# Bias and root of the degree as a 65th contraction row in the second graph convolution, with four aggregate buffers

## What was changed

The weights of the second convolution get a copy with 65 rows, the last of which is the bias. In the pass n = 1 the root of the degree is loaded into partition 64 of the aggregate's buffer instead of a tile of its own, and one matmul of 65 rows stands in place of two. In all four passes the aggregates lie in four buffers instead of two, and the scan waits for the product of two groups earlier than before. The other three passes keep their two matmuls.

```diff
+        c.w2_bias = sb("w2_bias", [HID2 + 1, HID2])
-        c.l2_row, c.l3_row1, c.l3_row2 = (sb(n, [P, D]) for n in ("l2_row", "l3_row1", "l3_row2"))
+        c.l2_row = sb("l2_row", [P, HID2])
+        c.l3_row1, c.l3_row2 = (sb(n, [P, D]) for n in ("l3_row1", "l3_row2"))
...
+        loads.append((c.w2_bias[0:HID2, :], a["L2_gnn_W2"]))
+        loads.append((c.w2_bias[HID2:HID2 + 1, :], a["L2_gnn_b2"].rearrange("(o n) -> o n", o=1)))
-        on_all(a["L2_gnn_b2"], c.l2_row[:, HID2:D], HID2)
...
+    own_bias = n == 1
...
-        degree = sb("degree", [1, GROUP])
-        agg, y = (sb(m, [P, GROUP], slots=2) for m in ("agg", "y"))
+        agg, y = sb("agg", [P, GROUP]), sb("y", [P, GROUP], slots=2)
+        degree = [x[wide:wide + 1, :] for x in agg] if own_bias else [x[:, :] for x in sb("degree", [1, GROUP])]
...
-                        pe.matmul(b_product[0:out_wide, :], c.gcn_w[n][:, :], agg[s][0:wide, :], start=True, stop=False)
-                        pe.matmul(b_product[0:out_wide, :], bias_row, degree[m][0:1, :], start=False, stop=True)\
-                          .then_inc(S["product"], 1)
+                        if own_bias:
+                            last = pe.matmul(b_product[0:out_wide, :], c.w2_bias[:, :], agg[m][0:wide + 1, :], start=True, stop=True)
+                        else:
+                            pe.matmul(b_product[0:out_wide, :], c.gcn_w[n][:, :], agg[m][0:wide, :], start=True, stop=False)
+                            last = pe.matmul(b_product[0:out_wide, :], bias_row, degree[m], start=False, stop=True)
+                        last.then_inc(S["product"], 1)
...
-                        wait_from(dve, S["product"], g - 1)
+                        wait_from(dve, S["product"], g - 3)
                         wait_from(dve, S["agg"], g)
-                        dve.tensor_tensor_scan(agg[s][0:wide, flow], mask[u][0:wide, flow], b_agg[0:wide, flow],
-                                               0.0 if begin else agg[1 - s][0:wide, entry],
+                        dve.tensor_tensor_scan(agg[u][0:wide, flow], mask[u][0:wide, flow], b_agg[0:wide, flow],
+                                               0.0 if begin else agg[(u - 1) % 4][0:wide, entry],
```

More of the change, by code:

```diff
@@ L1310, in gcn_pass @@
     norm_lag = 2
-    bias_row = (c.l2_row[0:1, 0:HID2], c.l2_row[0:1, HID2:D], c.l3_row1[0:1, :], c.l3_row2[0:1, :])[n]
+    own_bias = n == 1
+    bias_row = (c.l2_row[0:1, :], None, c.l3_row1[0:1, :], c.l3_row2[0:1, :])[n]
     root_degree = r.rdeg2 if weighted else r.rdeg3
@@ L1373, in step @@
                         wait_alone(sp, S["passed"], S["product"], g - 3)
-                        sp.dma_start(degree[s][:, :], root_degree[bass.ds(at(g) * GROUP, GROUP)].rearrange("(o n) -> o n", o=1))\
+                        sp.dma_start(degree[s], root_degree[bass.ds(at(g) * GROUP, GROUP)].rearrange("(o n) -> o n", o=1))\
                           .then_inc(S["degree_in"][s], 16)
```

## The program it belongs to

```python
def _gcn_conv(h, W, b, src, dst, norm, n_nodes):
    h = h @ W
    msg = h[src] * norm[:, None]
    out = jax.ops.segment_sum(msg, dst, num_segments=n_nodes)
    return out + b
...
x1 = relu(_gcn_conv(x, W1, b1, src, dst, norm, n))     # 128 -> 64
x2 = relu(_gcn_conv(x1, W2, b2, src, dst, norm, n))    # 64 -> 64
return concatenate([x1, x2], axis=1)
...
x = _layernorm(x + L2(x, edge_index, edge_weight, ...))
```

## Baseline

| what | value |
| --- | --- |
| median of 3 runs | 9394.54 us (9392.67 to 9396.32) |
| the profiled execution | 9391.69 us, its span 9389.7 us |
| TensorE, VectorE, ScalarE, GpSimd busy, share of the span | 82%, 67%, 45%, 62% |
| n = 1: scaled and summed into `both`, first to last | 7022.6 to 7704.5 us |
| n = 1, 7010 to 7220 us (210.00 us): busy TensorE, VectorE, ScalarE, GpSimd | 164.86, 170.89, 60.52, 138.23 us |
| granted TensorE clock, same stretch | 0.50 |
| granted TensorE clock, 7720 to 8400 us (n = 2) | 0.96 |

### One profiled run, no edit

How to read it: one execution, slowest core, us unless ns; L and a number is a source line. 1 busy time by engine, 2 the same in 40 slices (tenths; PEclk the granted TensorE clock), 3 DMA queues, 4 the chain that set the end, 5 groups by cost and what they waited for, 6 DMA issues and landing times. The chain is left out here.

```text
span 9389.7 us, 143164 instructions
## 1 busy us (share of the span) xinstructions
PE 7707.5 (82%) x26311; PEld 4179.4 (45%) x26311; DVE 6266.7 (67%) x18740; ACT 4198.3 (45%) x8828; POOL 5860.0 (62%) x6603
## 2 busy tenths in 40 slices
PE   4555567999989999999899999979987779975554
PEld 3445553444444444444566666644432225542222
DVE  5777772222244445666799999978988878875555
ACT  3666664444434444555444454445543335530000
POOL 4877777777744444444455555548866546657777
PEclk7666668999999999999867776769985559985555
DMA  3333334555545554555222222227777768863332
GB/s 84 96 93 99 102 97 120 146 146 146 146 141 153 151 151 139 152 153 154 82 74 77 74 76 75 73 76 225 231 203 187 185 176 269 270 208 103 105 103 85
DMA packets 1505118, 1273.63 MB, mean 136 GB/s; under 512 B 318039, under 2 KB 1216596, under 8 KB 1504988
## 3 DMA queue, kind: packets, MB, share of 16 engines
q1 hardware_dynamic: 1349164, 1034.55, 36.4%
q0 software_dynamic: 150528, 236.27, 11.0%
q10 hardware_dynamic: 5296, 1.42, 0.1%
HBM read 751.78 MB, written 529.56 MB: 136 GB/s over the span
## 5 line engine op out<-in xcount | busy, mean ns | idle before, releaser
L1075 POOL DMA_INDIRECT conv_src_rows<-t_h,conv_at_src x784 | 806.7, 1029 | 305.9 <-issue 190.0
L1580 ACT ACTIVATE gcn_y<-bank 64x512 f32<-64x512 f32 (+1 forms) x392 | 232.7, 594 | 1369.5 <-PE bank L1517 1369.5
L713 PE MATMUL bank<-wskip,node_x1T 128*128 128x128 f32 x784 | 303.8, 491 | 523.3 <-ACT node_x1T L743 523.3
L1212 ACT ACTIVATE conv_phi<-bank,phi_b 128x512 f32<-128x512 f32 x588 | 404.0, 687 | 656.1 <-PE bank L1150 656.1
L1268 DVE SCALAR_TENSOR_TENSOR conv_hT<-bank,proj_b,conv_convT 128x512 f32<-128x512 f32 x98 | 73.6, 751 | 846.2 <-ACT conv_convT L1226 846.2
L1502 PE MATMUL bank<-ident,gcn_summed 128*128 128x128 f32 (+1 forms) x1568 | 338.0, 356 | 360.9 <-DVE gcn_summed L1622 353.8
L1149 PE MATMUL bank<-conv_srcT,w_src 128*128 128x512 f32 x1176 | 607.7, 599 | 5.2 <-ACT conv_srcT L1187 3.9
L1150 PE MATMUL bank<-conv_ownT,w_own 128*128 128x512 f32 x1176 | 604.4, 596 | 0.0
L1517 PE MATMUL bank<-gcn_degree,l_row 1*64 1x512 f32 (+1 forms) x784 | 589.6, 841 | 0.0
L1516 PE MATMUL bank<-gcn_agg,gcn_w 128*128 128x512 f32 (+2 forms) x784 | 581.0, 833 | 0.0
L653 POOL DMA_INDIRECT t_place<-node_stage,node_stage_row x392 | 468.2, 1194 | 155.6 <-issue 107.1
(11 more groups left out here) (327 smaller groups left out, 20863.5 us busy)
## 6 DMA issues: line engine op xcount, KB each, us to landing
conv_inv<-inv_count SPq DMA_DIRECT2D x294, 256.0 KB
t_h<-node_h_rows SPq DMA_DIRECT2D x196, 256.0 KB
t_h<-conv_rows SPq DMA_DIRECT2D x196, 256.0 KB, 3.3
gcn_mask<-same_next SPq DMA_DIRECT2D x392, 128.0 KB
gcn_res_rows<-t_x SPq DMA_DIRECT2D x196, 256.0 KB, 2.9
node_x_rows<-x SPq DMA_DIRECT2D x98, 256.0 KB, 3.4
t_x<-node_x_rows SPq DMA_DIRECT2D x98, 256.0 KB
t_x2s<-node_x_rows SPq DMA_DIRECT2D x98, 256.0 KB
```

Of the source, the lines that this page charges most:

```text
L1075: pool.indirect_dma_start(rows_[:, j * D:(j + 1) * D], None, table[:, :], bass.IndirectOffsetOnAxis(ap=index[:, j:j + 1], axis=0))\
```

## Expected

The prediction took VectorE, the engine nearest its limit, to bound the second convolution's step at 6.59 us. A gain of 43 us, less 3 us for the loop's turn, gave 9354 us, range 9342 to 9376.

## Timing with the edit

The kernel now needs 0.51% less time.

| | before | after |
| --- | --- | --- |
| median | 9394.54 us (9392.67 to 9396.32, 5 runs) | 9346.26 us (9343.35 to 9351.83, 5 runs) |
| ratio to the kernel before | | 0.9949, 95% interval 0.9935 to 0.9964 |
| span of the profiled execution | 9389.7 us | 9344.1 us |
| granted clock in the second convolution | 0.50 | 0.50 |

A forecast was written before the change was run, and what follows sets the result against it.

The forecast's parts named there:

- Only the wait is gained: Second convolution: taking out the 1.96 us bias product gains only VectorE's waits, (7.03 - 6.59) x 97 = 43 us.
- VectorE's step when nothing holds it: Second convolution: VectorE's own step of 6.59 us is what is left of a group's 7.03 us.
- The four buffers: Aggregate buffers: the wait they loosen ended no idle time of VectorE in the second convolution, so they gain nothing.
- the turn of the loop: Loop of the second convolution: its turn takes an estimated 3 us off the 43 us gain.
- The other side: Third convolution: clock held at 0.50 for some 100 us longer costs about 50 us, kernel 9405 us; chance of slower 0.02.
- a 65th row is free: Second convolution's matmul: a 65th row adds no pass, so eviction and root come nearly 2 us earlier.

## Review

### Why the prediction was right

**The main cause.** With the bias as a second product of 1.96 us, ScalarE could evict only after it. Working in order, ScalarE then came too late to the square root that VectorE needs for its reciprocal, and VectorE, the engine nearest its limit, waited for it 51 times, 36.8 us in all. In the kernel after that wait is 0.0 us, a group takes 6.60 instead of 7.03 us, and the second convolution 640.5 instead of 681.9 us; the kernel went from 9394.54 to 9346.26 us. With the product alone left out of the kernel before, and its two aggregate buffers as they were, the stage took 640.5 us too. That shows the cause.

**Only the wait is gained, not the product's time.** The prediction said that of the 1.96 us taken from TensorE's chain only VectorE's waits come back, 40 us instead of 1.96 x 98 = 192 us. The stage became 41.4 us shorter; the waits on record make up 36.8 us of that, and the other 4.6 us are not accounted for line by line. With the bias product cut to half of its columns, 0.85 us shorter, the kernel already took 9352.49 us. The kernel gained 48 us, and the 7 us beyond the stage are no merit of the prediction: 3.5 us lie ahead of the stage and are taken for scatter, and the kernel before itself had a median of 9391.92 us in 15 later runs. The measured 9346.26 us lies 8 us below the forecast of 9354 us.

**VectorE is what is left.** The prediction took VectorE's step when nothing holds it, 6.59 us, as the new floor, and a group now takes 6.60 us. With one VectorE instruction of 0.39 us left out of the kernel after, a group took 6.18 us and the kernel 9308.15 us.

**The four buffers.** The prediction gave the two more aggregate buffers nothing, because the wait that they loosen ended no idle time of VectorE. With the four buffers alone the ratio to before was 0.9998 (0.9988 to 1.0007).

**Where the floor was luck.** The prediction set all 97 steps at 6.59 us and took 3 us off the gain for the turn of the loop, an estimate that it worked out from no row; no run shows it. The code runs 84 of the steps in a loop, four a turn, and the others one by one before and behind it. The timelines (start in us, duration in us, instruction) show how long steps take, from one scaling of the gathered rows to the next. First four steps of the kernel before, from the first line to the second:

```profile
7199.79 0.39 DVE L1616 TENSOR_TENSOR gcn_src_scaled<-gcn_src_rows,e_w 128x256 f32<-128x256 f32 x1
...
7228.35 0.39 DVE L1616 TENSOR_TENSOR gcn_src_scaled<-gcn_src_rows,e_w 128x256 f32<-128x256 f32 x1
```

Then the kernel after: one step ahead of the loop (the first two lines) and four steps of the loop (from the third line to the last):

```profile
7065.13 0.39 DVE L1623 TENSOR_TENSOR gcn_src_scaled<-gcn_src_rows,e_w 128x256 f32<-128x256 f32 x1
...
7071.06 0.39 DVE L1623 TENSOR_TENSOR gcn_src_scaled<-gcn_src_rows,e_w 128x256 f32<-128x256 f32 x1
...
7205.31 0.39 DVE L1623 TENSOR_TENSOR gcn_src_scaled<-gcn_src_rows,e_w 128x256 f32<-128x256 f32 x1
...
7211.89 0.39 DVE L1623 TENSOR_TENSOR gcn_src_scaled<-gcn_src_rows,e_w 128x256 f32<-128x256 f32 x1
...
7219.09 0.39 DVE L1623 TENSOR_TENSOR gcn_src_scaled<-gcn_src_rows,e_w 128x256 f32<-128x256 f32 x1
...
7232.26 0.39 DVE L1623 TENSOR_TENSOR gcn_src_scaled<-gcn_src_rows,e_w 128x256 f32<-128x256 f32 x1
```

In the kernel after a step of the loop takes 6.58 to 6.61 us, but the one at its turn 7219.09 - 7211.89 = 7.20 us, 0.61 us more. Over 21 turns that is 13 us, not 3. A turn of four steps takes 7232.26 - 7205.31 = 26.95 us, so the loop takes 21 x 26.95 = 566 us, 12 us more than 84 x 6.59 us. The 13 steps outside the loop take the other 640.5 - 566 = 74.5 us, 11 us less than 13 x 6.59 us; the one shown takes 7071.06 - 7065.13 = 5.93 us. The prediction saw neither term. They cancel, and so the floor of 6.59 us fits the mean of 6.60 us by luck. The gain itself does not hang on it: four steps of the loop took 7228.35 - 7199.79 = 28.56 us before, 1.61 us more than now, so the loop brings some 34 us of the 41.4 us, and the steps outside it the rest.

**The other side did not come.** The prediction named one way to lose, a TensorE clock that stays low longer in the third convolution because the second has less matmul work. TensorE was less busy in the second one, but the granted clock of the third stood at 1.00 in both kernels from 46 us after the last copy into `gcn_both`, which ends the second one (7750 after 7704.5 us, 7705 after 7659.6 us). The windows of before (start and end, length in us; busy us with counts of TensorE, its weight loads, VectorE, ScalarE and GpSimd; granted clock, share of the transfer engines, GB/s):

```profile
7030.00:7700.00 670.00, 520.71 (x1138) 152.11 (x1136) 553.75 (x2084) 208.15 (x661) 380.03 (x462) 0.50 0.70 183
...
7725.00:7750.00 25.00, 20.72 (x80) 11.66 (x80) 11.54 (x26) 10.26 (x18) 19.61 (x26) 0.79 0.59 167
7750.00:7775.00 25.00, 25.00 (x115) 14.26 (x114) 23.33 (x76) 14.57 (x29) 20.03 (x24) 1.00 0.83 240
```

And of after:

```profile
7025.00:7655.00 630.00, 340.75 (x948) 125.02 (x946) 550.12 (x2085) 210.56 (x661) 388.11 (x466) 0.50 0.75 194
...
7680.00:7705.00 25.00, 19.26 (x81) 10.65 (x81) 11.70 (x26) 10.16 (x18) 19.91 (x25) 0.84 0.59 172
7705.00:7730.00 25.00, 25.00 (x115) 14.21 (x114) 23.20 (x77) 14.47 (x28) 19.91 (x25) 1.00 0.82 241
```

VectorE's busy time is nearly the same in both stretches, 553.75 and 550.12 us, though the second is 40 us shorter. So 36 us of VectorE's idle time went, from 116.25 to 79.88 us, and none of its work.

**Why a 65th row is free.** One product of 65 rows took 1.97 us, the one of 64 rows 1.97 us and the one of a single row 1.96 us, all over 512 columns at a granted clock of 0.50: the columns set the time and the rows do not. The Trainium skill, page "TensorE: Matmul & The Clock Gate", section "Why this matters for your kernels", says that a single matmul of 32 rows takes as long as one of 128. The trace agrees, for 1, 64 and 65 rows.

### What to carry to other kernels

A bias added by a matmul of one row took as long here as the matmul that it completes, 1.96 us; as one more row of that contraction it took nothing that can be measured. A partition has to be free for it. What taking it away is worth is not its duration but the wait that ends at the engine nearest its limit, here a reciprocal two engines further on. So follow the chain to that engine, take its step when nothing holds it as the floor, the turns of its loop included, and look there for the next gain.

### What was not expected

TensorE was granted half its clock, 1.2 GHz, all through the second convolution of the kernel before, although the records have it busy 520.71 of 670 us, 78%. Taking work away left the clock as it was, 0.50 at 340.75 of 630 us, 54%, so here less work for TensorE cost no clock.

The bias product over half of the columns took 1.11 us and not half of 1.96 us: if the time grows evenly with the columns, 2 x 1.11 - 1.96 = 0.26 us of the pair do not shrink with them. That is an estimate from two lengths.

Leaving 0.39 us of VectorE's work per group out of the kernel after, and no more, used up most of GpSimd's spare time: its wait for VectorE fell from 79.4 us to 15.9 us. In part its gathers grew longer, from 978 to 1053 ns in the mean between 7100 and 7600 us. So the gathers are likely the next limit, close behind VectorE; no run shows it.

VectorE's step holds time in which it waits for nothing but its own last result. These waits of the kernel after, 7010 to 7640 us (total us, times, longest us), come to 65.0 us, more than the change gained, and stood in the kernel before with nearly the same totals:

```profile
DVE gcn_rows L1656 <- DVE gcn_ln_shift L1643: 27.8, 84, 0.5
...
DVE gcn_ln_scale L1638 <- DVE gcn_inverse L1636: 22.1, 84, 0.4
DVE gcn_ln_moments L1695 <- DVE gcn_ln_stats L1690: 15.1, 83, 0.2
```

They come 83 and 84 times, as often as the loop has steps, and a step ahead of the loop does without them: it takes 5.93 us instead of 6.59 us with the same VectorE instructions. Why the loop has them is not shown.
